# Four graph layers in one software pipeline: weights by layer, one product fewer, other orders on three engines

## The diff under test

- Weights are loaded in four lists, one for each layer, on four semaphores: the first ahead of the loop, the others after the loads of graphs 0, 1 and 2. Their preparation stands in functions that act in one period only (0 to 3), in scratch bank `T`.
- The product of `adj_a` with `ones` in `attend0` is gone, and with it one of the two reciprocals that `add0` kept.
- VectorE's chains (`add0`, `add1`, `add2`, `exponents1`, `mixed1`) are cut into single steps, which stand between tiles and other steps. `scores0` on ScalarE and `rstd_three` on GpSimd are cut in the same way.
- On TensorE `pair_sums` 0 to 3 and 4 to 6 stand behind each other; 7 stays by itself. `turn12` and `project0` stand earlier. On GpSimd `weights0` stands behind tile 5 and no longer behind tile 4.

```diff
             def attend0(a):
...
-                mm(X0[:, 0:F + 1], prob0[:, a.slot2, :], h0[:, a.slot2, 0:F + 1], start=True, stop=True)
-                mm(X0[:, F + 1:F + 2], adj_a[:, a.offset % ADJ_RING, :], ones[:, 0:1], start=True, stop=True)\
+                mm(X0[:, 0:F + 1], prob0[:, a.slot2, :], h0[:, a.slot2, 0:F + 1], start=True, stop=True)\
                     .then_inc(s_at0, 1)
...
+                if u == 0:
+                    load(weights1, s_w1)
+                if u == 1:
+                    load(weights2, s_w2)
+                if u == 2:
+                    load(weights3, s_w3)
+
+            load(weights0, s_w0)
...
             # TensorE
             def period(u):
                 transpose_probs(at(u, 5), 1)
+                columns0(u)
+                filter_values(u)
+                turn12(u)
                 pair_sums(u - 1, 7)
+                out1_matrices(u)
+                project0(at(u, 0))
                 finish_scores(at(u, 4), 0)
-                turn12(u)
+                project12(u)
                 near3(at(u, 7))
-                project0(at(u, 0))
-                project12(u)
                 attend2(at(u, 5))
                 pair_sums(u, 0)
                 pair_sums(u, 1)
+                pair_sums(u, 2)
+                pair_sums(u, 3)
                 turn_back2(at(u, 5))
-                pair_sums(u, 2)
                 attend0(at(u, 0))
-                pair_sums(u, 3)
                 row_factors(at(u, 1))
                 finish_scores(at(u, 4), 1)
                 transpose_probs(at(u, 4), 0)
+                attend1(at(u, 1))
                 pair_sums(u, 4)
-                attend1(at(u, 1))
+                turn_weights2(u)
+                filter_hidden(u)
+                pair_sums(u, 5)
+                turn_weights1(u)
+                pair_sums(u, 6)
+                columns1(u)
                 turn0(at(u, -1))
-                pair_sums(u, 5)
-                pair_sums(u, 6)
-
+                output_row(u)
+
+            turn_weights0()
...
             # ScalarE
             def period(u):
                 copy_turned0(at(u, 0))
+                copy_probs(at(u, 5), 1)
                 relu_mix1(at(u, 2))
-                copy_probs(at(u, 5), 1)
                 tiles(u, 0)
+                copy_h0(at(u, 0))
                 copy_turned12(u)
+                tanh_scores0(at(u, 0))
                 tiles(u, 1)
-                scores0(at(u, 0))
+                exp_scores0(at(u, 0))
                 copy_projected(u)
-                copy_attended2(at(u, 5))
+                filter_radial(u)
                 tiles(u, 2)
                 tiles(u, 3)
+                copy_near3(at(u, 7))
+                tiles(u, 4)
+                copy_attended2(at(u, 5))
                 factors1(at(u, 1))
                 exps(at(u, 4), 0)
-                copy_near3(at(u, 7))
                 relu_attended2(at(u, 5))
-                tiles(u, 4)
                 tiles(u, 5)
-                copy_probs(at(u, 4), 0)
+                filter_softplus(u)
                 tiles(u, 6)
                 copy_nbr1(at(u, 1))
+                copy_probs(at(u, 4), 0)
                 exps(at(u, 4), 1)
                 tiles(u, 7)
...
             # VectorE
             def period(u):
-                variance(at(u, 6), 16, u, 2, s_st2, s_ag2)
+                variance2(at(u, 6), u)
                 check_adj(at(u, 0))
+                tiles(u, 0)
+                leaky1(at(u, 2))
+                tiles(u, 1)
                 add1(at(u, 2))
-                tiles(u, 0)
-                tiles(u, 1)
+                most(at(u, 4), 0)
+                stats1(at(u, 2))
                 tiles(u, 2)
+                score_matrices(u)
+                weights1_ready(u)
+                weights2_scaled(u)
                 tiles(u, 3)
-                exponents1(at(u, 1), at(u, LAG))
-                most(at(u, 4), 0)
-                variance(at(u, 2), 8, u, 1, s_st1, s_ag1)
+                filter_scaled(u)
+                max1(at(u, 1), at(u, LAG))
                 tiles(u, 4)
+                exponents1(at(u, 1))
+                variance1(at(u, 2), u)
                 tiles(u, 5)
+                tiles(u, 6)
+                weights1(at(u, 1))
+                recip0(at(u, 0))
                 add0(at(u, 0))
-                weights1(at(u, 1))
-                tiles(u, 6)
+                leaky2(at(u, 5))
+                stats0(at(u, 0))
+                filter_exponents(u)
+                normed2(at(u, 5))
                 most(at(u, 4), 1)
+                filter_bias(u)
+                variance0(at(u, 0), u)
+                output_row_kept(u)
+                weights2_ready(u)
                 tiles(u, 7)
+                out1_kept(u)
+                recip1(at(u, 1))
                 add2(at(u, 5))
+                stats2(at(u, 5))
+                normed_three(u)
                 mixed1(at(u, 1))
-                normed_three(u)
-
+
+            weights0_ready()
...
             # GpSimd
             def period(u):
...
                 tiles(u, 4)
+                tiles(u, 5)
                 weights0(at(u, 0))
-                tiles(u, 5)
                 tiles(u, 6)
                 tiles(u, 7)
+                shifted_three(u)
+                mask(at(u, LAG))
                 rstd_three(u)
-                mask(at(u, LAG))
```

More of the change, by code:

```diff
@@ L233, in build @@
         E = bank[6:8]
-        s_w = sem("weights_loaded")
+        s_w0 = sem("weights_of_layer0_loaded")
+        s_w1 = sem("weights_of_layer1_loaded")
+        s_w2 = sem("weights_of_layer2_loaded")
+        s_w3 = sem("weights_of_layer3_loaded")
+        s_ws0 = sem("weights_of_layer0_ready")
+        s_ws1 = sem("weights_of_layer1_ready")
+        s_ws2 = sem("weights_of_layer2_ready")
         s_ones = sem("ones_set")
@@ L896, in build @@
-        weights += [(vec[FH * h:FH * (h + 1), 7:8], w_attn.rearrange("(f k) -> f k", k=1)) for h in range(H)]
-        LOADS = len(weights)
+        weights0 = [(ident[:, :], ident_in), (w0x[:, 0:F], W0),
+                    (vec[:, 0:1], a0.rearrange("(f k) -> f k", k=1)[0:F]),
+                    (vec[:, 1:2], a0.rearrange("(f k) -> f k", k=1)[F:2 * F])]
+        weights1 = [(w1x[:, 0:F], W1),
+                    (vec[:, 2:3], a1.rearrange("(f k) -> f k", k=1)[0:F]),
+                    (vec[:, 3:4], a1.rearrange("(f k) -> f k", k=1)[F:2 * F])]
@@ new lines, in build @@
+        weights2 = [(vec[FH * h:FH * (h + 1), 7:8], w_attn.rearrange("(f k) -> f k", k=1)) for h in range(H)]
+        weights2 += [(raw[:, 0, :], W_l), (raw[:, 1, :], W_r), (heads[:, :], heads_in)]
+        weights3 = [(radial[:, 0:1], widths.rearrange("(f k) -> f k", k=1)),
+                    (radial[:, 1:2], offsets.rearrange("(f k) -> f k", k=1)),
+                    (w1f[:, :], fw1), (ow2s[:, :], ow2),
+                    (vec[:, 4:5], fb1.rearrange("(f k) -> f k", k=1)),
+                    (vec[:, 5:6], fb2.rearrange("(f k) -> f k", k=1)),
+                    (vec[:, 6:7], ob1.rearrange("(f k) -> f k", k=1)),
+                    (brow[:, 1, :], ob2.rearrange("(k f) -> k f", k=1)),
+                    (w2f[:, :], fw2), (win[:, :], w_in2f), (ow1s[:, :], ow1)]
@@ L923, in _, with load @@
         def _(sp):
[L924 to L929, removed]
+            def load(weights, semaphore):
+                for to, source in weights:
+                    sp.dma_start(to, source).then_inc(semaphore, 16)
             def period(u):
@@ L940, in period @@
                     sp.dma_start(adj_a[:, ring, :], a.pick(adj)).then_inc(s_aa[ring], 16)
+                if u == 0:
[5 more added lines that the diff above has]
+            load(weights0, s_w0)
+            for k in range(4):
+                sp.sem_inc(s_store[k], 16)
             in_main_loop(period)
@@ L961, in _ @@
[L961 to L978, removed]
+            def turn_weights0():
+                pe.wait_ge(s_w0, 16 * len(weights0))
+                nc.tensor.transpose(T[:, 0:F], w0x[:, 0:F], ident[:, :]).then_inc(s_wT, 1)
@@ new lines, in columns0, with turn_weights1 @@
+            def columns0(u):
+                if u != 0:
+                    return
+                pe.wait_ge(s_wTC, 1)
+                mm(T[:, 256:258], raw[:, 2, :], vec[:, 0:2], start=True, stop=True).then_inc(s_wa, 1)
+            def turn_weights1(u):
+                if u != 0:
+                    return
+                pe.wait_ge(s_w1, 16 * len(weights1))
+                pe.wait_ge(s_ws0, 1)
+                nc.tensor.transpose(T[:, 0:F], w1x[:, 0:F], ident[:, :]).then_inc(s_wT, 1)
@@ new lines, in columns1, with turn_weights2 @@
+            def columns1(u):
+                if u != 0:
+                    return
+                pe.wait_ge(s_wTC, 2)
+                mm(T[:, 256:258], raw[:, 3, :], vec[:, 2:4], start=True, stop=True).then_inc(s_wa, 1)
+            def turn_weights2(u):
+                if u != 1:
+                    return
```

(189 more changed lines are left out.)

199 lines of the change are left out of this document (69 added, 130 removed).

## The program it belongs to

```python
x = _layernorm(x + _L0_gnn_ref(x, adj, ...))   # attention by tanh scores, masked by adj
x = _layernorm(x + _L1_gnn_ref(x, adj, ...))   # attention by leaky-ReLU scores, plus adj @ h
x = _layernorm(x + _L2_gnn_ref(x, adj, ...))   # 8 heads, pairwise scores, see below
x = _layernorm(x + _L3_gnn_ref(x, adj, ...))   # filter network over the distances, here 0 or 1

# L0, its last two lines
su = jnp.sum(att_mat, axis=1)[:, :, None]
return jnp.where(su == 0, node_embedding, last_h)

# L2, the costly part: 128 x 128 x 8 x 16 values for every graph
g_sum = g_r[:, :, None, :, :] + g_l[:, None, :, :, :]
e = jnp.einsum('bijhf,f->bijh', jax.nn.leaky_relu(g_sum, SLOPE), w_attn)
e = jnp.where(adj_mat[..., None] == 0, -jnp.inf, e)
a = jax.nn.softmax(e, axis=2)
```

## Where the time went without the edit

| what | value |
|---|---|
| time, median of 3 runs | 1163.26 us (1163.24 to 1164.57) |
| the profiled execution's own time | 1164.27 us |
| its span in the profile | 1162.5 us |
| busy, whole span: TensorE / VectorE / ScalarE / GpSimd | 1100.3 / 1061.9 / 1046.2 / 1000.7 us |
| busy in the 580 us from 500 to 1080: the same four | 576.62 / 561.16 / 552.15 / 538.54 us |
| chain of waits that ended last, by engine | PE 87%, ACT 4%, issue 1%, DVE 1%, POOL 1% |
| period in the middle: start of `finish_scores` to its next start | 599.84 to 615.95 us |

### One profiled run, no edit

How to read it: one execution, slowest core, us unless ns; L and a number is a source line. 1 busy time by engine, 2 the same in 40 slices (tenths; PEclk the granted TensorE clock), 3 DMA queues, 4 the chain that set the end, 5 groups by cost and what they waited for, 6 DMA issues and landing times.

```text
span 1162.5 us, 25961 instructions
## 1 busy us (share of the span) xinstructions
PE 1100.3 (95%) x8602; PEld 527.8 (45%) x8602; DVE 1061.9 (91%) x2433; ACT 1046.2 (90%) x2809; POOL 1000.7 (86%) x834
## 2 busy tenths in 40 slices
PE   2689999999999999999999999999999999999795
PEld 1434444444444444444444444444444444443253
DVE  3389999999999999999999999999999999998486
ACT  1389999999999999999999999999999999999598
POOL 0199999999999999999999999999999999999565
PEclk9999999999999999999999999999999999999897
DMA  1000000000000000000000000000000000000013
GB/s 39 12 10 11 6 11 11 11 11 6 11 10 11 10 6 10 12 10 10 5 11 11 10 10 6 10 11 10 11 6 11 11 11 8 2 2 1 1 47 100
DMA packets 29808, 14.87 MB, mean 13 GB/s; under 512 B 3927, under 2 KB 29676, under 8 KB 29676
## 3 DMA queue, kind: packets, MB, share of 16 engines
q1 hardware_dynamic: 29676, 13.20, 3.9%
HBM read 9.00 MB, written 4.19 MB: 11 GB/s over the span
## 4 chain that ended last, share of the span: by engine, by line
PE 87%; ACT 4%; issue 1%; DVE 1%; POOL 1%; ACTq 0%; POOLq 0%; DVEq 0%
PE bank L992 40%; PE bank L1003 10%; PE bank L1106 6%; PE bank L1019 6%; PE bank L1006 2%; PE bank L1056 2%; PE bank L1087 2%; PE bank L1115 2%; PE bank L1068 2%; ACT Z L423 1%; PE bank L1080 1%; PE bank L1096 1%; PE bank L1070 1%; PE bank L1069 1%; PE bank L1072 1%
## 5 line engine op out<-in xcount | busy, mean ns | idle before, releaser
L1595 POOL TENSOR_TENSOR Z<-gl,gx 128x896 f32<-128x896 f32 x512 | 848.3, 1683 | 67.9 <-ACT gl L1240 55.9
L1417 DVE TENSOR_TENSOR Z<-bank,gx 128x1024 f32<-128x1024 f32 x512 | 598.2, 1210 | 0.4 <-ACT gl L1240 0.4
L992 PE MATMUL bank<-Z,ssum 128*32 128x512 f32 x4096 | 518.6, 601 | 3.7 <-issue 3.1
L1182 ACT ACTIVATE Z<-Z 128x896 f32<-128x896 f32 x512 | 506.9, 990 | 3.6 <-POOL Z L1595 3.5
L1180 ACT ACTIVATE Z<-gl,gr 128x128 f32<-128x128 f32 x512 | 227.0, 443 | 0.0
L992 PEld LDWEIGHTS bank<-Z,ssum 128*32 128x32 f32 x4096 | 103.5, 111 | 140.9 <-issue 113.1
L1191 ACT ACTIVATE prob<-bank,negmax 128x128 f32<-128x128 f32 x512 | 148.9, 400 | 0.0
L1003 PE MATMUL bank<-gl,slin 128*128 128x512 f32 x256 | 137.9, 620 | 0.0
L1426 DVE TENSOR_REDUCE negmax<-bank 128x4 f32<-128x512 f32 x128 | 87.2, 681 | 7.7 <-PE bank L1006 7.7
L1200 ACT ACTIVATE pT<-bank 128x512 f32<-128x512 f32 x128 | 83.7, 654 | 2.9 <-PE bank L1019 2.9
L1019 PE MATMUL bank<-ident,prob 128*128 128x128 f32 x512 | 80.7, 280 | 1.8 <-ACT prob L1191 1.7
(11 more groups left out here) (187 smaller groups left out, 1683.1 us busy)
## 6 DMA issues: line engine op xcount, KB each, us to landing
xin<-x_dram SPq DMA_DIRECT2D x64, 64.0 KB, 2.0
adj_a<-adj_dram SPq DMA_DIRECT2D x64, 64.0 KB, 1.8
out_dram<-Z SPq DMA_DIRECT2D x16, 256.0 KB, 2.3
vec<-L_gnn_w_attn_dram SPq DMA_DIRECT2D x8, 0.1 KB
ident<-ident_dram SPq DMA_DIRECT2D x1, 64.0 KB
w0x<-L_gnn_W_dram SPq DMA_DIRECT2D x1, 64.0 KB
w1x<-L_gnn_W_dram SPq DMA_DIRECT2D x1, 64.0 KB
raw<-L_gnn_W_l_dram SPq DMA_DIRECT2D x1, 64.0 KB
```

Of the source, the lines that this page charges most:

```text
L992: last = mm(E[half][32 * c:32 * c + 32, :], ssum[:, t, :], Z[:, half, t, c::4, :], start=(t == 0), stop=False, skip_group_check=True)
L1182: A(Z[:, half, t, last:TILES, :], Z[:, half, t, last:TILES, :], ACT.Relu).then_inc(s_za, 1)
L1417: V.tensor_tensor(Z[:, half, t, 0:count, :], bcast(GL[g.slot2][:, 0:N].rearrange("p (a j) -> p a j", a=1), [F, count, N]), bcast(minus_gr, ...
L1595: G.tensor_tensor(Z[:, half, t, first:TILES, :], bcast(gl[:, g.slot2:g.slot2 + 1, :], [F, TILES - first, N]), bcast(minus_gr, [F, TILES - ...
```

## On the chip

New time over old: 0.9464, so faster.

The changed kernel takes 1101.53 us (median of 4 runs, 1100.45 to 1102.15), the kernel before 1163.58 us beside it: ratio 0.9464, 95% interval 0.9448 to 0.9481, so 62 us less.

| stretch of the span | before | after | difference |
|---|---|---|---|
| start to the first pair sums | 61.83 us | 53.72 us | -8.1 us |
| first pair sums to the last phase | 1038.08 us | 981.82 us | -56.3 us |
| last phase | 62.59 us | 63.16 us | +0.6 us |

What follows compares the result with a forecast made beforehand. The prediction took TensorE to set the loop's pace, with the other engines close behind. From 1163 us it took 38 in the loop and 15 ahead of it, giving 1110, put at 1108 us for shrinking transitions; range 1086 to 1132.

Steps and rivals of the forecast that it cites:

- the loop: Main loop: period falls from 16.11 to 15.5 us, 0.6 us less over some 63 periods, 38 us in all.
- the stretch ahead of it: Before the loop: first graph transposed perhaps 20 us earlier, some 5 us given back in periods 0 to 3, net 15 us.
- VectorE's dependent steps: VectorE in the loop: its own dependent steps fill its period; cutting them apart with tiles between brings it below 15.5 us.
- the gain of TensorE: TensorE in the loop: 0.21 us for a product and 0.42 us for three fewer runs leave 15.48 us a period.
- shrink with the runs too: TensorE's transitions to other products shrink with fewer runs of pair sums, taking the forecast from 1110 to 1108 us.
- The product with the ones: TensorE in the loop: dropping this product saves 0.21 us a period.
- The floors: Other engines limit the loop's gain: GpSimd needs about 15.2 us a period, ScalarE 15.5, VectorE below 15.5 once cut apart.
- The second term: Periods 0 to 3, whose chains are serial: the preparation moved into them gives some 5 us back.
- The way to slower: TensorE waits about 1.65 us each period for GpSimd's later layer 0 product: about 1211 us; slower given 0.05.

## Review

### Why the prediction was right, and where its steps missed

The forecast was 1108 us (1086 to 1132) and the kernel took 1101.5. The direction and the range held, but two terms were mis-sized in opposite ways: the loop gave 56 us and not 38 to 40, the stretch ahead of it 8 and not 15. That the total came within 7 us of the forecast is in part luck.

**The main cause.** Before the change two engines were full at the same time: TensorE had no idle time in a period of 16.11 us, and VectorE's order of then needs 16.0 us a period too. The change took about 1.1 us from each (TensorE 0.18 for the product and 3 x 0.31 for the runs, VectorE 16.0 less 14.9, read from start to start), and only so could the period fall to 15.24 us. Each half alone gives nothing in the loop: with VectorE's chains back in one piece the changed kernel took 1175.7 us, at a period of 16.48 us, and with TensorE's two savings undone 1155.7 us, where the period is again 16.14 us and the 8 us that are left lie ahead of the loop. These do not add up to the gain, since each by itself takes back all of the loop's gain. That VectorE's dependent steps filled its period, and that cutting them apart was needed, was a step of the prediction and held: a step whose next one waits for it costs 0.39 us, the same step with an independent one behind it 0.26. The section "The DRAIN you can't avoid" of the page "VectorE: DVE Perf Modes" in the Trainium skill says that eight copies took as long with a semaphore after each as with one after the last, and that a next operation which is not held starts earlier. The trace agrees with the second: the step behind starts 0.13 us earlier where it waits for nothing. No run here tries the first, as every dependent step of these chains waits for the one ahead of it.

**Where the gain of TensorE was too small in the sum.** The prediction counted 0.14 us for each run of pair sums, from the run's own excess, and 0.42 us for three runs. With three more runs put into the changed kernel the period grew by 0.72 us and the time by 43 us, to 1144.7; TensorE first used up 0.2 us of waits, so a run cost about 0.31 us. Left out were the 0.10 us in the product behind a run and the 0.09 us in the product ahead of it, where TensorE goes between products of 32 output rows and full-width ones; the prediction named them only as "shrink with the runs too", for 2 us. The Trainium skill's page "TensorEngine Tiling (Array Packing)", section Key Properties, says that a change of tiling mode drains the engine; the trace agrees in that each run costs these 0.31 to 0.33 us beyond its steps.

**The product with the ones.** The prediction took 0.21 us a period. Where TensorE is full, with the runs of pair sums split, putting it back cost 10.9 us, about 0.18 us a period. Put back alone into the changed kernel it cost 6.1 us.

**The floors.** The prediction stopped at 15.5 us, which it took for ScalarE's floor: the period less ScalarE's idle time of 0.65 us in the view of waits. The period went below it. Two rows of ScalarE in the kernel before show why:

```profile
599.78 1.02 ACT L1182 ACTIVATE Z<-Z 128x896 f32<-128x896 f32 x1
601.45 0.38 ACT L1216 ACTIVATE x12T<-bank 128x256 f32<-128x256 f32 x1 [0.65 <-PE bank L1040]
```

From start to start that is 1.67 us; where ScalarE does not wait, the next instruction starts 0.84 us after the same one (604.74 to 605.58 in the changed kernel). So ScalarE waited 0.83 us and its floor was about 15.3 us: the printed length runs past the point at which the next instruction could start, and the idle time in the view of waits leaves that out. The same holds after the change: between `exp` and the copy `gl` no idle time is printed, yet 0.51 us lie between their starts (609.47 to 609.98), and 0.22 in the kernel before (603.57 to 603.79), as `gl` now waits for TensorE. That leaves ScalarE 15.24 less 0.29, about 14.95 us of work: its own new order helped too, as `tanh` takes 0.25 us to the next start with a tile behind it (608.08 to 608.33) and took 0.40 with `exp` behind it (603.17 to 603.57).

**What sets the period now** is no engine's floor but a ring over two engines, which the prediction did not have: ScalarE's last tile, the pair sums of step 7 to `project12` on TensorE, the copy of `gl`, and ScalarE's work to the next last tile. That is about 4.0 us on TensorE, 11.1 on ScalarE and two handovers of 0.1 us. A small product of TensorE put inside that stretch cost 15.2 us, the same product in `attend0`, outside it, 6.1 us. The second is not nothing, because `attend0` lies on another ring of the same two engines, which had 0.07 us a period to spare.

**Ahead of the loop** the prediction took 20 us for the earlier start and 5 us given back by preparation inside the periods. With all weights ahead of the loop again the kernel took 8.2 us more: the start is 18.6 us earlier, but 11 us come back. The second term was mis-sized, by half. My reading, which no run tests apart, is that the preparation is a chain over three engines, and the early periods, which have little other work, wait for it.

**The way to slower**, TensorE waiting for GpSimd's product of layer 0, which stands one tile later, did not come: in the middle of the loop `attend0` starts 0.28 us behind the transposition before it, as soon as that lets it, at 614.92 us. The prediction left out that `attend0` itself stands one step of pair sums later on TensorE, behind step 3 and no longer behind step 2. GpSimd's product of that period had ended 0.2 us earlier, as its timeline has it:

```profile
614.26 0.46 POOL L1787 TENSOR_TENSOR prob<-exp,turned 128x128 f32<-128x128 f32 x1
```

Not tried: the new orders of ScalarE and of GpSimd undone by themselves. So it was not shown how much of them the 15.24 us need.

### What to carry to other kernels

When two engines are full in the same period, a change to one shows nothing until the other is relieved too; read the occupancy from start to start, since the printed lengths overlap and hide both waits and slack. On VectorE, put an independent step between two that depend on each other; on TensorE, keep products of one tiling together. Once all engines are near full, look for the ring of waits across engines, and test it by putting the same small piece of work inside and outside of it. The place outside may lie on another ring that is nearly as long.

### What was not expected of the hardware

A run of products of 32 output rows costs 0.33 us beyond its steps: 0.14 in the run, 0.10 in the product behind it, 0.09 in the one ahead of it. And a chain of VectorE with its steps in one piece, back in its old order beside new orders on the other engines, was slower (1175.7 us) than the kernel that had all orders old (1163.6 us): in each period VectorE waited 0.4 to 0.5 us for the attention of layer 0 on TensorE, and TensorE 0.9 us for VectorE's normalised rows, waits that the view of waits shows in neither kernel.
